# Router, ranks, second values and second rows change their units in an attention part

### What is the reference?

```python
h = _layernorm(x) * (1 + ca) + sa
q = rms_norm(h) @ q_w.T + q_b          # 16 heads of 16 features, rotary on q and k
k = rms_norm(h) @ k_w.T + k_b
v = h @ v_w.T + v_b
weights = sigmoid(q @ k.T / 4); weights = weights / sum(weights)
x = x + ga * ((weights @ v) @ o_w.T + o_b)
h = _layernorm(x) * (1 + cb) + sb
probs = sigmoid(h @ router_w.T + routing_bias)       # 8 experts, the best 2 are taken
```

### What was edited?

- TensorE: ranks and router move from unit 0, ahead of `attend(0)`, to unit 1, behind attend and `quad_by_token`, and into bank 1. The second values move from unit 1 to unit 2. The first rows stay in unit 0 but stand last in it, in bank 1; the second rows move from unit 2 to unit 3, behind the second queries and keys, and into bank 0. At the end of iteration 7 and behind it the order stays.
- The waits on the banks follow: first values wait for the first half of `modulate`, second values for logits and slots, ranks for the first rows kept, second rows for the first queries scaled, `output_by_feature` for the second rows kept.
- ScalarE: `next_done` counts halves of `modulate`; the second rows are kept after the sigmoid of unit 4 and the router's sigmoid follows that of unit 3.
- VectorE: logits and slots come behind `divide_quad` of the batch before.
- POOL: `times_cos` of tile 1 goes ahead of `tag`, `bias_x` ahead of scatter 1; scatter 1 and 3 wait for one sigmoid more.

```diff
-        ranks = a_ps[:, 0, 2 * NT * E:3 * NT * E]
+        def ranks(bank):
+            return a_ps[:, bank, 2 * NT * E:3 * NT * E]
...
                     if coming:
                         times_cos(b + 1, 0)
+                        times_cos(b + 1, 1)
                     if b >= 3:
                         ds.tag(pool, b - 3)
                     scatter(b, 0)
-                    if coming:
-                        times_cos(b + 1, 1)
-                    scatter(b, 1, 5)
                     if past:
                         bias_x(b - 1)
+                    scatter(b, 1, 6)
                     scatter(b, 2, 7)
                     if past:
                         norm.invert(pool, b - 1)
-                    scatter(b, 3, 8)
+                    scatter(b, 3, 9)
...
                             pe.wait_ge(h_split, b + 1)
                             if b >= 3:
-                                pe.wait_ge(logits_kept, b - 2)
-                            if b >= 4:
-                                pe.wait_ge(ds.placed, b - 3)
+                                pe.wait_ge(next_done, KC * (b - 3) + 1)
+                        if t == 2 and b >= 3:
+                            pe.wait_ge(logits_kept, b - 2)
                         if t == 2 and b >= 4:
-                            pe.wait_ge(ds.rows_kept, 2 * (b - 4) + 1)
+                            pe.wait_ge(ds.placed, b - 3)
...
-                    if t == 1 and b >= 4:
-                        pe.wait_ge(ds.rows_kept, 2 * (b - 3))
...
                 def output_by_feature(b, coming):
                     pe.wait_ge(heads_done, QUADS * (b + 1))
+                    if b >= 2 and b < B - 1:
+                        pe.wait_ge(ds.rows_kept, 2 * (b - 1))
...
-                        if u == 0 and b >= 2:
-                            pe.wait_ge(next_done, b - 1)
-                            if b >= 3:
-                                ds.rank(pe, b - 3, ranks)
-                            route(b - 2)
-                            if b >= 3:
-                                ds.make_rows(pe, b - 3, 0, a_ps[:, 1, :])
                         attend(b, par, u)
...
                             if u == 1:
                                 quad_by_token(b - 1, QUADS - 1)
+                                if b >= 3:
+                                    pe.wait_ge(ds.rows_kept, 2 * (b - 3) + 1)
+                                    ds.rank(pe, b - 3, ranks(1))
+                                if b >= 2:
+                                    route(b - 2, 1)
...
-                        if b >= 3 and u == 2:
-                            if coming:
-                                pe.wait_ge(v_kept, 2 * (b + 1) + 2)
-                            pe.wait_ge(ds.rows_kept, 2 * (b - 3) + 1)
-                            ds.make_rows(pe, b - 3, 1, a_ps[:, 1, :])
...
                             if u == 0:
                                 values(b + 1, 0, 1)
-                            elif u == 1:
+                            elif u == 2:
                                 values(b + 1, 2, 3)
-                            elif u in (2, 3):
+                            if u in (2, 3):
                                 queries_keys(b + 1, u - 2)
...
+                        if b >= 3 and u == 0:
+                            pe.wait_ge(next_done, KC * (b - 1))
+                            ds.make_rows(pe, b - 3, 0, a_ps[:, 1, :])
+                        if b >= 3 and u == 3:
+                            if coming:
+                                pe.wait_ge(qk_scaled, NT * (b + 1) + 1)
+                            ds.make_rows(pe, b - 3, 1, a_ps[:, 0, :])
...
-                        if b >= 3 and u in (1, 3):
-                            ds.keep_rows(act, b - 3, u // 2, a_ps[:, 1, :])
-                        if b >= 2 and u == 2:
+                        if b >= 3 and u == 1:
+                            ds.keep_rows(act, b - 3, 0, a_ps[:, 1, :])
+                        if b >= 3 and u == 4:
+                            ds.keep_rows(act, b - 3, 1, a_ps[:, 0, :])
+                        if b >= 2 and u == 3:
                             act.wait_ge(logits_kept, b - 1)
                             ds.probabilities(act, b - 2)
...
-                    if b >= 2:
-                        keep_logits(b - 2)
-                    if b >= 3:
-                        ds.place_tokens(dve, b - 3, ranks)
                     if coming:
                         keep_values(n, 0)
                     if past:
                         divide_quad(p, QUADS - 1)
+                    if b >= 2:
+                        keep_logits(b - 2, 1)
+                    if b >= 3:
+                        ds.place_tokens(dve, b - 3, ranks(1))
                     if coming:
                         keep_values(n, 1)
                         rotate(n, 0)
```

More of the change, by code:

```diff
@@ L1685, in output_by_feature @@
                     pe.wait_ge(heads_done, QUADS * (b + 1))
+                    if b >= 2 and b < B - 1:
+                        pe.wait_ge(ds.rows_kept, 2 * (b - 1))
+                    if not coming:
+                        pe.wait_ge(logits_kept, b)
+                        pe.wait_ge(ds.placed, b - 1)
                     if coming:
@@ L1705, in next_by_feature, with route @@
                     transposes(nc.tensor, c, a_ps, rows_by_token(b)).then_inc(xT_done, 1)
-                def route(b):
-                    pe.wait_ge(next_done, b + 1)
+                def route(b, bank):
+                    pe.wait_ge(next_done, KC * (b + 1))
                     for t in range(NT):
                         for k in range(KC):
-                            last = nc.tensor.matmul(a_ps[:, 0, t * E:(t + 1) * E], c.hT[:, k, b, t * P:(t + 1) * P],
+                            last = nc.tensor.matmul(a_ps[:, bank, t * E:(t + 1) * E], c.hT[:, k, b, t * P:(t + 1) * P],
                                                     router_w[:, k, :], start=k == 0, stop=k == KC - 1)
@@ L1742, in iteration @@
                                 next_by_feature(b - 1, coming)
-                        if b >= 3 and u == 2:
-                            if coming:
-                                pe.wait_ge(v_kept, 2 * (b + 1) + 2)
-                            pe.wait_ge(ds.rows_kept, 2 * (b - 3) + 1)
-                            ds.make_rows(pe, b - 3, 1, a_ps[:, 1, :])
                         if not coming and u == 15:
-                            pe.wait_ge(next_done, b)
-                            ds.rank(pe, b - 2, ranks)
-                            route(b - 1)
+                            pe.wait_ge(next_done, KC * b)
+                            ds.rank(pe, b - 2, ranks(0))
+                            route(b - 1, 0)
                             ds.make_rows(pe, b - 2, 0, a_ps[:, 1, :])
@@ L1807, in _ @@
                 next_by_feature(B - 1, False)
-                route(B - 1)
+                route(B - 1, 0)
             @block.scalar
@@ L1842, in modulate @@
                     for k in ks:
-                        last = nc.scalar.activation(c.hT[:, k, b, :], a_ps[:, k, :], ACT.Identity,
-                                                    bias=c.mod[:, 1, SB, k, b:b + 1],
-                                                    scale=c.mod[:, 1, CB, k, b:b + 1])
-                    if KC - 1 in ks:
-                        last.then_inc(next_done, 1)
+                        nc.scalar.activation(c.hT[:, k, b, :], a_ps[:, k, :], ACT.Identity,
+                                             bias=c.mod[:, 1, SB, k, b:b + 1],
+                                             scale=c.mod[:, 1, CB, k, b:b + 1]).then_inc(next_done, 1)
                 def iteration(b, par, past, coming, h_after=True):
@@ L2003, in normalise, with keep_logits @@
                     norm.apply(dve, b, rows_by_token(b), lambda t: c.x[:, b, t, :], xn_done)
-                def keep_logits(b):
+                def keep_logits(b, bank):
                     dve.wait_ge(c.start, 1)
                     dve.wait_ge(logits_done, b + 1)
-                    nc.vector.tensor_tensor(c.logits[:, b], a_ps[:, 0, 0:NT * E].rearrange("p (t e) -> p t e", t=NT),
+                    nc.vector.tensor_tensor(c.logits[:, b], a_ps[:, bank, 0:NT * E].rearrange("p (t e) -> p t e", t=NT),
                                             router_bias[:].unsqueeze(1).broadcast_to([P, NT, E]),
@@ L2064, in iteration @@
                     if not coming:
-                        keep_logits(p)
-                        ds.place_tokens(dve, b - 2, ranks)
+                        keep_logits(p, 0)
+                        ds.place_tokens(dve, b - 2, ranks(0))
                 norm_last.gather(lambda t: c.x[:, B - 1, t, :])
@@ L2102, in _ @@
                 ds.place_tokens(dve, B - 2, sc_ps[:, 3, 0:NT * E])
-                keep_logits(B - 1)
+                keep_logits(B - 1, 0)
 def silu_experts_part(c, ds, a, out):
```

### What does the profiler show before the change?

One profiled execution on the slowest core, in us unless ns is written; L12 is line 12 of the kernel. 1 busy time (PEld: TensorE's weight loads), 2 busy tenths in 40 slices (PEclk: granted clock), 3 DMA queues, 4 the chain that ended last, 5 costly groups with the idle time before them and its releaser, 6 DMA issues. The chain is left out here.

```text
span 1610.0 us, 29263 instructions
## 1 busy us (share of the span) xinstructions
PE 1464.9 (91%) x10406; PEld 1172.9 (73%) x10406; DVE 1140.0 (71%) x2334; ACT 929.5 (58%) x1172; POOL 417.0 (26%) x413
## 2 busy tenths in 40 slices
PE   6899999868999977899999999866999999999998
PEld 4788888757888875355545544446889999999987
DVE  4677777568878875665786686455568787877768
ACT  2566665434555534776776676743347777777752
POOL 1122322330001012232153344223213333333320
PEclk9899999989999987999999999987999999999999
DMA  7000000210000000120000000005038888888864
GB/s 275 1 1 0 0 0 0 79 42 1 0 0 0 0 27 1 70 91 1 2 29 12 22 25 22 18 18 195 28 103 231 231 234 235 231 236 232 235 157 157
DMA packets 65455, 130.51 MB, mean 81 GB/s; under 512 B 8249, under 2 KB 38754, under 8 KB 64866
## 3 DMA queue, kind: packets, MB, share of 16 engines
q1 hardware_dynamic: 51074, 110.37, 22.1%
q0 software_dynamic: 14304, 19.15, 5.7%
HBM read 97.50 MB, written 32.00 MB: 80 GB/s over the span
## 5 line engine op out<-in xcount | busy, mean ns | idle before, releaser
L1822 ACT ACTIVATE at_wide<-at_sc_ps 128x2048 f32<-128x2048 f32 x128 | 240.6, 1879 | 117.3 <-PE at_sc_ps L1658 116.1
L2276 POOL DMA_INDIRECT sums<-e_y,e_row_ids x78 | 121.6, 1559 | 247.8 <-ACT e_y L2431 235.9
L52 PE MATMUL e_gate_ps<-e_h_parts,e_w 128*128 128x256 f32 (+1 forms) x1128 | 176.9, 304 | 7.0 <-DVE e_w L2485 3.4
L2485 DVE TENSOR_TENSOR e_w<-e_raw,e_w 128x1024 fp32r<-128x1024 f32 x123 | 147.1, 1222 | 42.7 <-ACT e_w L2384 42.7
L52 PE MATMUL e_up_ps<-e_h_parts,e_w 128*128 128x256 f32 (+1 forms) x1128 | 175.0, 302 | 0.0
L52 PEld LDWEIGHTS e_gate_ps<-e_h_parts,e_w 128*128 128x128 f32 x1128 | 155.3, 193 | 14.7 <-DVE e_w L2485 3.5
L52 PEld LDWEIGHTS e_up_ps<-e_h_parts,e_w 128*128 128x128 f32 x1128 | 155.2, 193 | 7.9
L1672 PE MATMUL at_o_ps<-at_wide,at_v_ones 128*32 128x512 f32 x1024 | 142.5, 630 | 0.0
L2341 PE MATMUL e_down_ps<-e_w,e_hidden 128*128 128x256 f32 x936 | 127.9, 286 | 1.0 <-DVE e_hidden L2534 1.0
L2384 ACT ACTIVATE e_w<-e_raw 128x1024 fp32r<-128x1024 f32 x123 | 125.3, 1048 | 6.1 <-DMA e_raw<-in_experts 6.1
L1658 PE MATMUL at_sc_ps<-at_qT,at_kT 32*128 32x512 f32 x1024 | 96.3, 450 | 28.9 <-ACT at_wide L1822 26.9
(11 more groups left out here) (351 smaller groups left out, 2735.2 us busy)
## 6 DMA issues: line engine op xcount, KB each, us to landing
e_raw<-in_experts SPq DMA_DIRECT2D x123, 512.0 KB
e_rows_in<-slots SPq DMA_DIRECT2D x39, 272.0 KB
sums<-shared SPq DMA_DIRECT2D x17, 256.0 KB
x<-in_L_attn_x SPq DMA_DIRECT2D x8, 512.0 KB, 9.4
gate<-gates SPq DMA_DIRECT2D x4, 1024.0 KB
slots<-shared SPq DMA_DIRECT2D x15, 272.0 KB
out<-x SPq DMA_DIRECT2D x7, 512.0 KB, 3.1
e_sums<-sums SPq DMA_DIRECT2D x4, 512.0 KB, 4.4
```

The lines of the kernel that those rows point to most:

```text
L52: last = pe.matmul(out, left(i), right(j), start=n == 0, stop=n == len(steps) - 1)
L1822: nc.scalar.activation(wide[:, u % 2, :], sc_ps[:].rearrange("p n s -> p (n s)"), ACT.Sigmoid, scale=float(HD) ** -0.5).then_inc(sig_done, 1)
L2276: pool.indirect_dma_start(c.sums_dram[:, :], bass.IndirectOffsetOnAxis(ap=row_ids[:, j % 2, t:t + 1], axis=0), y[:, j % 2, t, :], None, co ...
L2485: nc.vector.tensor_tensor(w[:, buf, REST, q], raw[:, q], w[:, buf, HEAD, q].bitcast(F32), ALU.subtract).then_inc(w_split, 1)
```

### How fast was the old version?

| | us |
|---|---|
| median of three runs | 1613.15 |
| lowest, highest | 1610.79, 1613.45 |
| profiled execution, its own time | 1611.74 |
| its span on the core | 1610.00 |
| TensorE busy in the span | 1464.9 (91%) |
| VectorE, ScalarE, POOL busy | 1140.0, 929.5, 417.0 |

### Faster or slower?

Run time went down by 0.73%.

The changed kernel takes 1599.72 us as a median of four runs (1598.53 to 1600.45), against 1611.97 us for four runs of the kernel before on the same chip. The ratio is 0.9927, with an interval of 0.9913 to 0.994: 9.7 to 14.0 us faster. The forecast was 1605.4 and the range ended at 1600.5, so the direction was right and the size too small. The profiled execution took 1599.29 us, 12.45 less than the one before. Six more executions of the changed kernel, taken later, had a median of 1601.74 us against 1611.72; they are read with the last experiment.

What follows compares the result with a forecast made beforehand. TensorE busy throughout iterations 2 to 6, losing 13.1 us to a lowered clock. -9.3 + 1.8 + 0.8 - 1.1 = -7.8 us from 1611.74 gave 1603.9, 1605.4 as median; range 1600.5 to 1611.5.

Steps and rivals of the forecast that it cites:

- The bound: Iterations 2 to 6, second to sixth sigmoid: TensorE busy throughout, with 13.1 us together lost to a lowered clock.
- the full-clock sums: Work from second to sixth sigmoid at full clock: 15.27 us in iteration 2, 16.56 in iterations 3 to 6.
- ranks and router move from unit 0: Moving them to unit 1 between dense work wins 9.3 of 13.1 us lost to the clock; 3.8 stays lost.
- the wait: TensorE's 1.14 us wait for the sigmoid, 0.67 us of scores ahead of ranks and router, named as part of the cause.
- The rival in which the clock does not fall any more: Router now has dense work on both sides, so all 13.1 us is won: 1600.9 us, chance 0.17.
- Falls for longer, 1618.0: Unit 1's transposes count as idle, making 2.67 us in a row; 16.5 us lost instead of 13.1; chance 0.08.
- Second values out of unit 1: Moved to unit 2; free in iterations 2 to 6, costing 1.12 + 0.71 = 1.8 us in iterations 0 and 1.
- First values wait for the rest of h: Directly behind unit 0's attend, they wait for VectorE: 0.4 us in iteration 3, 0.1 in 4 to 6; 0.8 together.
- The waits that were costed at nothing: Second values for slots (0.6 us cover), the second rows' copy, and POOL's bias_x ahead of update_x (5.7 us cover): nothing.
- Iteration 7: Its rows fall into units paced by ScalarE: 12.67 us against 14.13, of which 1.1 us was taken as won.
- the clock term: The 3.8 us of clock loss kept: 1.7 us in half of iterations 3 to 6 and a quarter of iteration 2.

Runs made afterwards that it cites:

- the last experiment: The changed kernel rerun unaltered, 1601.74 us; beside it one with second values back in unit 1 in iterations 0 and 1, 1598.71 us; kernel before 1611.72.
- the runs behind `attend(0)`: Changed kernel, ranks and router back in unit 0 after attend(0): 1607.92 us; kernel before, only attend(0) moved ahead of them: 1609.76 us.
- the filled version behind `attend(0)`: Changed kernel, ranks and router in unit 0 after attend(0), 0.8 us of the sigmoid wait filled with discarded matmuls: 1607.57 us, ratio 0.997.

### Why was the prediction right and wrong?

*The bound* was read rightly. The excess over the full-clock sums was clock: with the clock up, iterations 2 to 6 take 15.17, 16.84, 16.53, 16.52 and 16.53, against sums of 15.27 and 16.56.

*The step that failed* is the term that kept 3.8 of the 13.1 us in "ranks and router move from unit 0": 1.7 us in half of iterations 3 to 6 and in a quarter of iteration 2. In its profiled execution the changed kernel keeps none of it, with a grant of 1.00 in each of iterations 2 to 6. The term was sized by iteration 3 of before, where the stretch stood in unit 0 behind the wait; in seven profiles with the block in unit 1 the clock fell in 3 of 42 iterations, not in about half. A fall that does come there costs about what I took, 1.5 us.

That the move gives clock back was right. Of what the prediction put it down to, the wait does not hold: filled down to 0.24 us, it leaves the medians where they were. One dense piece ahead of the block does not suffice either, as the runs behind `attend(0)` show. What it is in unit 1 that keeps the clock stays open, so no row could have sized the term. The rival in which the clock does not fall any more, at 1600.9 with a chance of 0.17, is what the profiled execution shows; the three later executions near 1603 us lie between it and the forecast of 1605.4. The base had a part as well: 1613.15 was the median of three executions, and four gave 1611.97, 1.2 less, which is more than the 0.8 by which the result lies outside the range.

*Falls for longer, 1618.0*: it did not come, and its reason is not borne out. It held transposes to be as good as idle, and 20 of them instead of 4 cost 2.7 us of clock in the median where 16 more narrow matmuls an iteration cost 11.4.

*Second values out of unit 1*: 0.61 in iteration 1 (0.71 was taken), with TensorE idle there as forecast. In iteration 0 the forecast was 1.12 lost, and its stretch from second to sixth sigmoid went from 15.44 to 15.08: the clock had risen earlier. First the kernel before, then the changed one:

```profile
631.32:646.76 15.44, 15.44 (x104) 8.33 (x108) 4.67 (x6) 7.53 (x5) 2.51 (x2) 0.84 0.00 1
```

```profile
632.16:647.24 15.08, 13.94 (x104) 7.00 (x108) 4.68 (x6) 7.52 (x5) 2.50 (x2) 0.94 0.01 1
```

A granted 0.94 instead of 0.84, with TensorE idle for 1.1 us: the cost is there and is hidden by the clock. That is luck: in nine profiles in which iteration 0 has the code of the changed kernel, this stretch took 15.0 to 16.5 us, and the kernel before with `attend(0)` moved, in which it has the code of before, took 14.05.

*First values wait for the rest of h*: 0.8 was taken, some 0.3 found, and in iteration 3 another 0.3 of another kind. VectorE and TensorE in iteration 3:

```profile
788.23 1.22 DVE L1903 TENSOR_TENSOR at_h_parts<-hT,at_h_parts 128x1024 fp32r<-128x1024 f32 x1
```

```profile
788.42 1.06 PE L1670 MATMUL at_o_ps<-at_wide,at_v_ones 128*32 128x512 f32 x8 [0.21 <-issue]
789.50 1.68 PE L52 MATMUL at_a_ps<-w_v,at_h_parts 128*128 128x256 f32 x12
```

The rest of h ends at 789.45 and the values start at 789.50, 1.08 behind the attend instead of 0.99: 0.1 of wait. The attend itself started 0.95 behind its scores (787.47) instead of 0.67, with 0.21 idle that the row calls issue, a term the forecast lacks. In iteration 4 the values start 1.05 behind the attend: 0.06.

*The waits that were costed at nothing* cost nothing. VectorE, ScalarE, POOL and VectorE again, iteration 4:

```profile
851.86 0.15 DVE L1331 SCALAR_TENSOR_TENSOR ds_slots<-shared 128x4 int32<-128x4 f32 x1
```

```profile
859.42 0.60 ACT L1346 ACTIVATE shared<-at_a_ps 128x512 f32<-128x512 f32 x1 [1.13 <-PE at_a_ps L1338]
860.10 1.88 ACT L1825 ACTIVATE at_wide<-at_sc_ps 128x2048 f32<-128x2048 f32 x1
```

```profile
864.10 2.38 POOL L1519 TENSOR_TENSOR x<-x,at_gate_bias 128x1024 f32<-128x1024 f32 x1
```

```profile
872.94 1.23 DVE L1997 TENSOR_TENSOR x<-x,hT 128x1024 f32<-128x1024 f32 x1
```

Slots end at 852.01 and the second values start at 852.54: 0.5 of cover, 0.6 was forecast. The copy of the second rows ends at 860.02 and the sixth sigmoid starts at 860.10 with no wait. `bias_x` ends at 866.48, 6.5 us ahead of `update_x`; the 5.7 of before grew.

*Iteration 7*: with its sixth sigmoid of before at 1033.19 there were 1.36 us to win, not 1.46; 1.21 came and 1.1 was taken. Its 12.82 stands 0.15 above the sum of 12.67.

Put together: the forecast of -7.8 missed the measured -12.45 by 4.65. Of it, 3.8 is the clock term, 1.5 iteration 0 (1.12 + 0.36), 0.1 iteration 1, some 0.5 the first values and 0.1 iteration 7; against it stand the 0.83 and 0.62 around attention, which the forecast left out. That leaves 4.6.

### What carries over to other kernels?

A digit of 9 in a clock line can hide some 12 us in 1600: cut a repeated stretch by hand, compare it with the sum of its parts from start to start, and put the excess beside its granted clock. Where TensorE is busy and the clock still falls, look for matmuls of few columns behind full weight loads; moving them to another unit can bring the clock back though not one matmul less is issued (10406 in both profiles). Such falls differ from execution to execution: the first four of the changed kernel lay within 1.9 us, the next six spread over 7.3. So a place is shown better only when it holds at several moments and in several profiles; shift it by parts of a microsecond and count the falls before believing it.

### What did the runs show of the hardware?

- The clock fell with TensorE busy all through: with the router twice, 4.0 us of matmuls of 32 and 8 columns gave 0.91 in each of iterations 4 to 6. In iteration 7, where TensorE was idle for 2.05 of 14.60 us, the same stretch left 1.00. In another kernel, 4.5 us of transposes and such matmuls mixed gave 1.00 in iterations 4 and 5 and 0.91 in iteration 6.
- A fall can show behind the stretch or within it. In iteration 4 of the filled version behind `attend(0)` the router still takes 1.93 us, and the rows behind it 1.07 instead of 0.60. In iteration 4 of the kernel before the router itself takes 3.05 us, while the clock is at 0.50 from 848.0 on the earlier trace rows:

```profile
847.44 3.05 PE L1711 MATMUL at_a_ps<-at_router_w,hT 128*128 128x8 f32 x16
```

- Executions of one kernel differ with their clock: ten of the changed kernel lie between 1596.05 us, with a mean granted clock of 0.968, and 1603.33, with 0.959.
